# A 512-column second product for blocks 2 to 13 of a two-stage conditioned MLP

## The diff under test

For blocks 2 to 13 the high part of the activations meets both parts of the weights in one matmul: the two parts lie side by side in `w2s`, and each of the 16 pairs of 256 columns becomes one of 512. Every tile then has a PSUM bank of its own, two in `ps_o` and two in `ps_h`; its second half (the low weights' part) is copied out by ScalarE (`low_part`) and added to the first by VectorE (`join`). The 16 products with the low part of the activations stay at 256 columns and come last. The gate, that VectorE multiplied in on the way out of PSUM, is multiplied in by GpSimd over the whole block, as is the bias, and the residual comes one step later. From block 3 on GpSimd also does the two small passes on mean and variance that VectorE did. The weights of stage f = 1 are split in step 3 instead of steps 5 to 7, and the GELU table is loaded ahead of the tanh. Blocks 0, 1, 14 and 15 keep the old second product (`plain_step` is the old `step` of TensorE).

```diff
-        gated = sb("gated", [P, BW])
+        gated = [sb(f"gated{q}", [P, BW]) for q in range(2)]
+        side = [sb(f"side{j}", [P, D]) for j in range(2)]
...
-        w2_hi = [sb(f"w2_hi{f}", [P, HC, D], F32R) for f in range(2)]
-        w2_lo = [sb(f"w2_lo{f}", [P, HC, D], F32R) for f in range(2)]
+        w2s = [sb(f"w2_split{f}", [P, HC, 2, D], F32R) for f in range(2)]
+        w2_hi = [w2s[f][:, :, 0, :] for f in range(2)]
+        w2_lo = [w2s[f][:, :, 1, :] for f in range(2)]
...
+        wide_psum = (ps_o[:, 0:2, :], ps_o[:, 2:4, :],
+                     ps_h[:, 2, :].rearrange("p (m d) -> p m d", d=D), ps_h[:, 3, :].rearrange("p (m d) -> p m d", d=D))
...
-            def reciprocal_std(b, q):
+            def reciprocal_std(b, q, own=True):
+                if own:
+                    pool.wait_ge(s_aggr, b + 1)
+                    nc.gpsimd.tensor_tensor(vare[q][:], mv[q][:, :, 1], eps4[:], ALU.add).then_inc(s_var, 1)
+                    nc.gpsimd.tensor_tensor(negm[q][:], mv[q][:, :, 0], minus4[:], ALU.mult).then_inc(s_negm, 1)
...
-            def neg_mean_rstd(b, q):
+            def neg_mean_rstd(b, q, n=-1):
+                pool.wait_ge(s_negm, b + n)
...
+            def times_gate(b, q, f):
+                upd = gated[q][:].rearrange("p (t d) -> p t d", d=D)
+                pool.wait_ge(s_gated, NT * b + NT)
+                nc.gpsimd.tensor_tensor(upd, upd, gate[f].unsqueeze(1).broadcast_to([P, NT, D]),
+                                        ALU.mult).then_inc(s_mult, 1)
+            def add_gated_bias(b, q, f):
+                upd = gated[q][:].rearrange("p (t d) -> p t d", d=D)
+                pool.wait_ge(s_mult, b - (WIDE0 - 1))
+                nc.gpsimd.tensor_tensor(upd, upd, gateb[f][:].unsqueeze(1).broadcast_to([P, NT, D]),
+                                        ALU.add).then_inc(s_upd, 2)
...
-            def step(i, q, fprev, fnext, tail=False, split=None):
-                add_bias(i - 2, fprev[0], 1)
-                if split:
-                    for h in range(2):
-                        split_lo(*split[:3], h, s_wsplit_hi, split[3] + h)
+            def step(i, q, fprev, fnext, plain=False, tail=False, split=False):
+                if plain:
+                    add_bias(i - 2, q, fprev, 1)
+                else:
+                    times_gate(i - 2, q, fprev)
...
-                add_bias(i - 1, fprev[1], 0)
+                if not plain:
+                    add_gated_bias(i - 2, q, fprev)
+                if split:
+                    for h in range(2):
+                        split_lo(w1_lo[1], w1[1], w1_hi[1], h, s_wsplit_hi, 1 + h)
+                    for h in range(2):
+                        split_lo(w2_lo[1], w2[1], w2_hi[1], h, s_wsplit_hi, 3 + h)
...
             act.dma_start(brow[0:1, 0:2, :].rearrange("p m d -> p (m d)"), ada_rows[:, 0:2 * D]).then_inc(s_brow[0], 16)
+            act.wait_ge(s_const, 1)
+            nc.scalar.activation(table[:], mhalf[:, 0:1], ACT.Gelu)
             act.wait_ge(s_cond, 16)
             nc.scalar.activation(th[:], ct, ACT.Tanh, scale=0.5).then_inc(s_tanh, 1)
-            act.wait_ge(s_const, 1)
-            nc.scalar.activation(table[:], mhalf[:, 0:1], ACT.Gelu)
...
-            def step(i, q, f, fnext, last=False, tail=False, split=None):
+            def low_part(b, t):
+                act.wait_ge(s_o, NT * b + (t + 1))
+                nc.scalar.activation(side[t % 2][:], wide_psum[t][:, 1, :], ACT.Copy).then_inc(s_side, 1)
+            def step(i, q, f, fnext, last=False, tail=False):
...
                     n_high(i + 1, 1 - q)
-                if split:
-                    for h in range(2):
-                        split_hi(*split, h)
                 if not tail:
...
                     normalise(i + 2, q, fnext)
+                if not last:
+                    for t in range(NT):
+                        if t >= 2:
+                            act.wait_ge(s_gated, NT * (i - 1) + (t - 1))
+                        low_part(i - 1, t)
...
             normalise(4, 0, 0)
+            for h in range(2):
+                split_hi(w1_hi[1], w1[1], s_w1l[1], h)
+            for h in range(2):
+                split_hi(w2_hi[1], w2[1], s_w2l[1], h)
             with act.Fori(1, PAIRS - 1) as k:
...
-            step(NB - 3, 1, 0, 0, split=(w1_hi[1], w1[1], s_w1l[1]))
-            step(NB - 2, 0, 0, 1, split=(w2_hi[1], w2[1], s_w2l[1]))
+            step(NB - 3, 1, 0, 0)
+            step(NB - 2, 0, 0, 1)
             step(NB - 1, 1, 0, 1)
...
-            def variance(b, q, centred=True):
+            def variance(b, q, own=False, negated=False):
...
                 ins.then_inc(s_aggr, 1)
-                dve.wait_ge(s_aggr, b + 1)
-                if centred:
-                    nc.vector.tensor_scalar(negm[q][:], mv[q][:, :, 0], -1.0, None, ALU.mult)
-                nc.vector.tensor_scalar(vare[q][:], mv[q][:, :, 1], EPS, None, ALU.add).then_inc(s_var, 1)
+                if own:
+                    dve.wait_ge(s_aggr, b + 1)
+                if negated:
+                    nc.vector.tensor_scalar(negm[q][:], mv[q][:, :, 0], -1.0, None, ALU.mult).then_inc(s_negm, 1)
+                if own:
+                    nc.vector.tensor_scalar(vare[q][:], mv[q][:, :, 1], EPS, None, ALU.add).then_inc(s_var, 1)
...
+            def join(b, q, t):
+                if t == 0:
+                    dve.wait_ge(s_res, b - 1)
+                dve.wait_ge(s_side, NT * (b - WIDE0) + (t + 1))
+                nc.vector.tensor_tensor(gated[q][:, t * D:(t + 1) * D], wide_psum[t][:, 0, :],
+                                        side[t % 2][:], ALU.add).then_inc(s_gated, 1)
...
-            def step(i, q, fprev, fnext, last=False, tail=False):
+            def step(i, q, fres, fnext, tail=False):
...
                     variance(i + 2, q)
-                g_low(i, q, 0)
-                g_low(i, q, 1)
-                residual(i - 2, fprev[0])
-                g_low(i, q, 2)
-                g_low(i, q, 3)
-                if not last:
-                    n_low(i + 1, 1 - q)
-                gate_half(i - 1, fprev[1], 0)
+                for c in range(HC):
+                    g_low(i, q, c)
+                n_low(i + 1, 1 - q)
+                residual(i - 3, 1 - q, fres)
                 if not tail:
                     scale_rows(i + 2, fnext)
-                gate_half(i - 1, fprev[1], 1)
+                else:
+                    residual(i - 2, q, fres)
+                for t in range(NT):
+                    join(i - 1, 1 - q, t)
+            def last_step():
+                for c in range(HC):
+                    g_low(ALL - 1, 1, c)
+                gate_half(ALL - 2, 0, 1, 0)
+                residual(ALL - 3, 1, 1)
+                gate_half(ALL - 2, 0, 1, 1)
...
-            def first_product(i, q, f, c, first=False):
+            def first_product(i, q, f, c, first=False, after_wide=False):
                 if not first:
                     pe.wait_ge(s_glo, HC * i + (c + 1 - HC))
+                if after_wide and c >= 2:
+                    pe.wait_ge(s_gated, NT * (i - 2) + (c + 1))
                 terms = [(w, n, k) for n in (n_hi[q], n_lo[q]) for k in range(KD) for w in (w1_hi[f], w1_lo[f])
...
                                                start=(c == 0 and n == 0), stop=(c == HC - 1 and n == 2))
-                if t % 2 == 1 or (last and t == 2):
+                ins.then_inc(s_o, 1)
+            def wide_product(b, q, f):
+                pe.wait_ge(s_ghi, HC * b + HC)
+                pe.wait_ge(s_gated, NT * b)
+                for t in range(NT):
+                    if t >= 2:
+                        pe.wait_ge(s_glo, HC * (b + 1) + (t + 1))
+                    for c in range(HC):
+                        nc.tensor.matmul(wide_psum[t], g_hi[q][:, c, t * P:(t + 1) * P], w2s[f][:, c, :, :],
+                                         start=(c == 0), stop=False)
+                pe.wait_ge(s_glo, HC * b + HC)
+                for t in range(NT):
+                    for c in range(HC):
+                        ins = nc.tensor.matmul(wide_psum[t][:, 0, :], g_lo[q][:, c, t * P:(t + 1) * P],
+                                               w2_hi[f][:, c, :], start=False, stop=(c == HC - 1))
                     ins.then_inc(s_o, 1)
-            def step(i, q, f, fprev, behind=0, first=False):
+            def plain_step(i, q, f, fprev, behind=0, first=False):
...
+            def step(i, q, f, fprev):
+                for c in range(HC):
+                    first_product(i, q, f, c, after_wide=True)
+                transposes(i + 1)
+                wide_product(i - 1, 1 - q, fprev)
...
-            step(1, 1, 0, 0, behind=2, first=True)
-            step(2, 0, 0, 0)
+            plain_step(1, 1, 0, 0, behind=2, first=True)
+            plain_step(2, 0, 0, 0)
```

More of the change, by code:

```diff
@@ L37 @@
 EPS = 1e-6
+WIDE0 = 2
 HEAD = 2
@@ L101, in build @@
         mhalf = sb("mhalf", [P, NT])
+        eps4 = sb("eps4", [P, NT])
```

(124 more changed lines are left out.)

## What the kernel has to compute

```python
emb = silu(t) @ ada_w + ada_b                     # shift, scale, gate_msa
norm = where(m, layernorm(x) * (1 + scale) + shift, 0)
fwd = gelu(norm @ ssm_w1 + ssm_b1) @ ssm_w2 + ssm_b2
bwd = gelu(norm @ bwd_w1 + bwd_b1) @ bwd_w2 + bwd_b2   # the two flips cancel
x = x + gate_msa * where(m, fwd + bwd, 0)
ff_ada = silu(t) @ ffada_w + ffada_b              # shift_mlp, scale_mlp, gate_mlp
h = gelu_tanh((layernorm(x) * (1 + scale_mlp) + shift_mlp) @ ff_w1 + ff_b1)
out = x + gate_mlp * (h @ ff_w2 + ff_b2)
```

## Where the time went without the edit

| | us |
|---|---|
| median of 3 runs | 212.1 (211.88 to 212.29) |
| the profiled execution | 211.81 |
| its span | 210.0 |

### One profiled run, no edit

The page is one execution under the profiler, slowest core; times in us unless marked ns, Lnnn a source line. Parts: engine busy times, 40 slices in busy tenths (PEclk is TensorE's granted clock), DMA queues, the critical chain, the costliest instruction groups (busy, mean ns, idle before and its releaser), DMA issues.

```text
span 210.0 us, 3688 instructions
## 1 busy us (share of the span) xinstructions
PE 205.5 (98%) x1319; PEld 184.8 (88%) x1319; DVE 175.6 (84%) x368; ACT 134.8 (64%) x235; POOL 124.3 (59%) x96
## 2 busy tenths in 40 slices
PE   7999999999999999999999999999999999999993
PEld 3778898999989898998989899898989989898993
DVE  6798999899898898899999797969878796453645
ACT  4469897929386594949778392947749294835400
POOL 2545696567582917949493937749294865527040
PEclk9999999999999999999999999999999999999999
DMA  6997840000000000000000000020202001020205
GB/s 199 345 403 272 259 165 0 5 0 0 3 0 0 2 0 2 0 0 0 3 0 0 0 5 0 0 103 2 100 0 100 0 35 65 0 100 0 100 3 200
DMA packets 5345, 12.96 MB, mean 62 GB/s; under 512 B 722, under 2 KB 1106, under 8 KB 5332
## 3 DMA queue, kind: packets, MB, share of 16 engines
q1 hardware_dynamic: 5186, 12.72, 16.7%
q10 hardware_dynamic: 146, 0.07, 0.1%
HBM read 8.60 MB, written 4.19 MB: 61 GB/s over the span
## 4 chain that ended last, share of the span: by engine, by line
PE 96%; DVE 2%; issue 0%; DVEq 0%
PE ps_o L793 43%; PE ps_h L775 42%; PE ps_n L758 7%; PE ps_h L744 2%; PE ps_o L738 1%; PE ps_h L732 1%; PE ps_n L793 1%; DVE xhat L576 0%; PE ps_h L738 0%; DVE norm L586 0%; DVE norm L641 0%; DVE norm L637 0%; DVE gated L719 0%; DVE X L725 0%; DVE warm L614 0%
## 5 line engine op out<-in xcount | busy, mean ns | idle before, releaser
L270 POOL TENSOR_TENSOR gated<-gated,gateb 128x512 f32<-128x512 f32 x30 | 49.0, 1633 | 60.0 <-DVE gated L554 59.9
L440 ACT ACTIVATE ps_h<-ps_h,cond 128x512 f32<-128x512 f32 x64 | 42.3, 661 | 51.5 <-PE ps_h L775 48.7
L793 PE MATMUL ps_o<-w_hi,g_hi 128*128 128x256 f32 x252 | 72.4, 287 | 0.0
L793 PE MATMUL ps_o<-w_hi,g_lo 128*128 128x256 f32 x252 | 71.3, 283 | 0.0
L793 PE MATMUL ps_o<-w_lo,g_hi 128*128 128x256 f32 x252 | 71.3, 283 | 0.0
L775 PE MATMUL ps_h<-n_hi,w_hi 128*128 128x512 f32 x128 | 50.2, 392 | 0.0
L775 PE MATMUL ps_h<-n_hi,w_lo 128*128 128x512 f32 x128 | 50.0, 391 | 0.0
L793 PEld LDWEIGHTS ps_o<-w_lo,g_hi 128*128 128x128 f32 x252 | 48.3, 192 | 0.1
L793 PEld LDWEIGHTS ps_o<-w_hi,g_hi 128*128 128x128 f32 x252 | 48.3, 192 | 0.1
L793 PEld LDWEIGHTS ps_o<-w_hi,g_lo 128*128 128x128 f32 x252 | 48.3, 192 | 0.0
L547 DVE TENSOR_TENSOR g_lo<-ps_h,g_hi 128x512 fp32r<-128x512 f32 x64 | 42.0, 681 | 7.1 <-ACT g_hi L443 6.8
(11 more groups left out here) (71 smaller groups left out, 196.9 us busy)
## 6 DMA issues: line engine op xcount, KB each, us to landing
X<-x SPq DMA_DIRECT2D x7, 512.0 KB, 5.7
y<-X SPq DMA_DIRECT2D x7, 512.0 KB, 2.6
w<-ssm_bwd_w SPq DMA_DIRECT2D x4, 256.0 KB, 6.9
w<-ff_w SPq DMA_DIRECT2D x4, 256.0 KB, 5.5
adaw<-ada_w SPq DMA_DIRECT2D x3, 256.0 KB, 4.6
adaw<-ffada_w SPq DMA_DIRECT2D x3, 256.0 KB, 6.3
X<-x SPq DMA_DIRECT2D x2, 256.0 KB, 3.2
b2s<-b SPq DMA_DIRECT2D x1, 384.0 KB, 7.6
```

The lines of the kernel that those rows point to most:

```text
L270: nc.gpsimd.tensor_tensor(half, half, gateb[f][:].unsqueeze(1).broadcast_to([P, 2, D]), ALU.add).then_inc(s_upd, 1)
L440: nc.scalar.activation(ps_h[:, c, :], ps_h[:, c, :], func, bias=b1s[:, f * HC + c:f * HC + c + 1]).then_inc(s_gelu, 1)
L793: ins = nc.tensor.matmul(dst, g[:, c, t * P:(t + 1) * P], w[:, c, :], start=(c == 0 and n == 0), stop=(c == HC - 1 and n == 2))
```

## Forecast, written ahead of the run

The prediction took TensorE to bound the kernel from the head to the last store. Its shorter stream saves 2.3 us and the rest nothing: 212.1 - 2.3 = 209.8 us, range 208.8 to 211.6.

## Measured

The edit saved 1.2% of the run time.

| | before | after |
|---|---|---|
| median of four timed runs, us | 212.19 (211.88 to 212.48) | 209.62 (209.34 to 209.77) |
| span of the profiled execution, us | 210.0 | 207.8 |

The ratio is 0.9877, with a 95% interval of 0.9859 to 0.9895: 2.57 us less.

The account below looks back on a forecast made before the run.

Parts of the forecast that it names:

- TensorE bounds the kernel from end to end: Head to last store: TensorE busy 98% of the span, chain of waits 96% PE, clock never reduced.
- The sum: Second products of twelve blocks: 0.012 us saved per pair, 0.19 for a block's 16 pairs, 2.3 us in all.
- the price is a cost of each start: TensorE's paired products: columns stay the same, only the smaller cost of each start is saved, 0.240 against 0.228 us.
- the table load lay off the path: ScalarE in the head: the removed load ended 1.8 us before its next work, which waited for GpSimd; gain nothing.
- VectorE would have less work: VectorE per step: loses the variance pass (1.28 us) and two gate passes, gains four joins (1.7 us); less work overall.
- moving the small passes to GpSimd gives nothing: VectorE's variance pass, 1.28 us beside GpSimd, is taken off it; this should lie off the path.
- the joins fit: Start of next step: scaling ends at 0.6 us, last join at 2.3, before chunk 2 is due at 2.73.
- The way to the other side: Late copies and joins make TensorE wait 0.5 us in eleven steps: 5.5 us lost, 215.3 us; slower had 0.09.

## Looking back

### Why the prediction was right, and what of it stays open

The main cause of the 2.57 us less (212.19 to 209.62) is TensorE's own stream: 192 pairs of 256-column matmuls became 192 matmuls of 512 columns. With only these put back as pairs, and every other part of the change left in, the kernel took 211.85 us against 211.73 before, a ratio of 1.0006 (0.9995 to 1.0017).

- That TensorE bounds the kernel from end to end held. It is busy for 98% of the span before and after, its granted clock is at the full level (2.4 GHz, 1.00) before and after until its last matmul is done, and behind the head the trace has no wait of it. After the change the chain that ended last runs through VectorE and GpSimd from 195.92 us on, but from block 15's first product to the end both kernels took 20.3 us. So what its stream got shorter by came off the time.
- The sum was 0.012 us for a pair, 0.19 for a block, 2.3 for twelve blocks. Measured: a second product of 5.65 instead of 5.84 us, and 142.96 instead of 145.23 us for the twelve steps, 2.27 us. The interval of the runs' 2.57, 2.2 to 3.0, holds this; the other 0.3 us lie within it and show in no trace (the spans differ by 2.2).
- That the price is a cost of each start, and that the columns cost the same, is right as a count and open as a mechanism. Two narrow products take 2 x 0.119 us and a wide one 0.2275, but each pair made one also saves a weight load. With half the columns of weights in 144 narrow products (part of the product left out) a step took 11.85 us instead of 11.91, with a quarter 11.86, and with half the columns in 96 of the wide ones 11.96 (the last two from one execution each). So the price of a narrow product is not a fixed cost of its start alone, as fewer weights lowered it, nor simply the length of the weight load; what it is made of stays open. The Trainium skill, "TensorE: Matmul & The Clock Gate", section "Back-to-back issue gap", gives N / 2.4 + 2.5 ns at the full clock as the gap of a single, isolated matmul of N columns, and about 131 ns per matmul of 512 columns for a stream of weight loads and matmuls. By the formula, as an estimate, a pair would save 2.5 ns and 192 pairs 0.5 us; the traces show 0.011 to 0.012 us for a pair and 0.2275 us for a matmul of 512 columns in the stream, and the measurement decides.
- That the table load lay off the path held. One load less in the head leaves block 0's first product at 11.92 us instead of 11.95, since ScalarE then waits longer for GpSimd (3.21 us instead of 1.59). With the same head it started at 12.11 us when the pairs were put back and at 11.79 when the small passes were, so 0.03 says nothing.
- That VectorE would have less work held (175.6 to 164.9 us busy), and that moving the small passes to GpSimd gives nothing held too: with them back on VectorE it was busy 179.9 instead of 164.9 us, the kernel took 209.61 us, and the twelve steps took 142.96 us, as in the changed kernel.
- That the joins fit held, with a coarse reckoning. The forecast had VectorE's scaling end 0.6 us into a step, the last join at 2.3 and chunk 2 due at 2.73. In the two tightest steps the scaling ended at 1.10 and 0.94 and the last join at 2.65 and 2.48, with chunk 2 at 2.75. So the delay was short by 0.3 to 0.5 us. But chunk 2 waits only for tile 2's join, the first of the last pair, which ended at 2.31 and 2.14 and left 0.43 and 0.61 us: two errors that went opposite ways, and that they cost nothing here was in part luck. Later steps do not "just fit": there VectorE runs ahead, the last join ends 1.0 to 1.5 us in, and the room is 1.5 to 2.1 us.
- The way to the other side, copies and joins so late that TensorE waits 0.5 us in each of eleven steps, did not come: TensorE waits in no step.

### What to carry to other kernels

Where one engine is full and never waits, read the price of a change from the start-to-start times of its instructions, not from their durations: the 283 ns of a narrow matmul row hide that the next begins 0.120 us later. Two products with the same stationary operand can become one by laying their moving operands side by side, if PSUM has the banks and idle engines can take the copies: here ScalarE's and GpSimd's 16 us of added work each cost nothing, as the kernel with all of it and narrow pairs took 211.85 us against 211.73. Relief for an engine off the path is worth what it lets the bound engine do, and here that was nothing: 15 us of VectorE's busy time came and went without a trace in the time.

### What the runs showed of the hardware beyond that

VectorE can stand behind the rest of a pass of GpSimd. In the changed kernel the four residual passes of a step, 0.476 us each as a median, took 2.91 us, as the first of them met this pass of GpSimd, which ended at 66.58:

```profile
64.18 2.40 POOL L301 TENSOR_TENSOR gated<-gated,gateb 128x1024 f32<-128x1024 f32 x1 [0.25 <-issue]
```

The first residual pass began at 65.15 and took 1.722 us, the longest of all, until 0.29 us behind that end. With the small passes on VectorE, a 128x4 pass began at 71.86 and lasted to 73.42, and this pass of GpSimd ended at 73.39:

```profile
71.00 2.39 POOL L295 TENSOR_TENSOR gated<-gated,gates 128x1024 f32<-128x1024 f32 x1
```

The Trainium skill, "SBUF — State Buffer", section "SBUF: two separate sides", says that a VectorE operation with two inputs in SBUF and a GpSimd operation that reads SBUF exclude each other on a shared pair of ports, and that whichever starts first holds it for its whole instruction. The residual rows, with two operands in SBUF, agree. The 128x4 pass read one tile and waited too, so it was not only passes with two that did. Joins and low parts, which read one operand from PSUM, kept their 0.42 and 0.69 us while GpSimd ran.

And fewer columns of weights did not shorten the stream in proportion: with 12 of 16 narrow products shortened to 64 columns the sixteen took 1.84 us, to 32 columns 1.88, and with all at 128 columns 1.91.
